# Cross-attention block on one core: products with V by PSUM bank between scores, two output tiles, fewer and larger transfers

## The chip, the cores and the metric

One core of a Trainium2 chip runs the whole kernel in one launch. The metric is the device time of an execution in microseconds. Where a profile is read, one profiled execution of the same program is meant; its span runs from the first to the last instruction.

## The reference

A transformer decoder block on x of 2 x 1024 x 256, 16 heads of 16 channels, in float32:

```
xn1 = layernorm(x)*g1 + be1;  x = x + (causal_attention(xn1, xn1) @ W1 + b1)
xn2 = layernorm(x)*g2 + be2;  x = x + (attention(xn2, ctx) @ W2 + b2)      # ctx: 2 x 77 x 256
xn3 = layernorm(x)*g3 + be3;  out = x + (relu(xn3 @ Wf1 + bf1) @ Wf2 + bf2)  # hidden 1024
scores = q.k / 16**-0.5 = 4 q.k;  attention = softmax(scores) @ v
```

The scores are multiplied by 4, not divided, so the softmax is steep, and the kernel keeps q and k to about float32 precision although it multiplies them in bfloat16.

## The kernel before

**Stages.** Layer norm, projections to Q, K and V in four chunks of 512 rows (the setup); causal self attention; W1, second norm, Q of the cross attention; cross attention over 77 keys; W2, third norm and the feed-forward part.

**Groups.** Heads are handled four at a time. A group g (0 to 7) is four heads of one batch element; every attention stage runs over eight groups. Q and K are split into three bfloat16 parts (high, middle, low), stored to DRAM (L426) and loaded again as a stack of 96 rows: six blocks of 16 channels, Q parts 0,0,0,1,1,2 against K parts 0,1,2,0,1,0 (`QP`, `KP`), so that one matmul sums the six products. `load_blocks` (L428) issues one transfer of 16 channels x 4 heads x 1024 positions (128 KB) per block: twelve a group in self attention, six in cross. Self attention has three stack buffers, cross five. `load_stacks(g)` waits until the scores of the group that used the buffer before are issued, so in the loop the load for group g+2 is issued as group g starts.

**Softmax.** The running order first computes all scores of a group without a shift ("chunks", L954), 512 columns at a time in three PSUM banks, and VectorE takes their row maxima (L1194). GpSimd splits the negated maxima into three bfloat16 parts (L630), TensorE turns them to rows (L977), VectorE copies them to `shift_t` (L1207), and SyncE moves them in three transfers to three more rows of the Q stack (`load_shift`, L456; K has ones there). Then the scores are computed again with 99 rows (`score`, L992), in "units" of up to 512 columns of one head in three more banks; ScalarE takes the exponential (L779) into one of three probability slots; GpSimd zeroes what lies above the diagonal (`mask`, L647).

**Products with V.** A group's keys come in six steps (key tiles 0, 1, 2, 3, then 4 and 5, then 6 and 7; one step of 77 keys in cross). After the last unit of a step, TensorE runs the whole product of the step before (`product`, L1009): for each key tile, each of the two PSUM banks of the output (512 positions each) and each head, 32 columns of weights: 16 of V, 16 of ones, whose rows become the sums of the softmax. `v_group` holds V in this layout for three groups. After a group's last product ScalarE copies the 128 x 1024 output to `out_t` (L783), a single tile, so the copy waits until the transfers that read the copy before have landed.

**Division.** SyncE moves the sums (`pack_sums`, L389) and the heads (`pack_heads`, L397, one transfer a head) out of `out_t`. For every second group VectorE inverts the sums (L1222), SyncE stores them to DRAM (L469) and spreads them over the channels (L479), and VectorE multiplies the heads (L1231).

**What sets the order.** `Attention.order` (L109) writes one list of operations by hand-set positions: units of scores, products, chunks 1.35 groups ahead (2.3 in cross), shifts 0.12 after a group's last chunk. TensorE runs the list in order; ScalarE, VectorE, GpSimd and SyncE walk the same list and do their part of each entry, so each is in order too. `moves` puts the packs, the inversion, the store, the spread and the division at units of the next group, `load_at` the loads. SyncE issues all transfers but one on one queue. In the setup its order is: stores of units 0 to 17 with the loads of group 0 and, after unit 11, of group 1 between them, then the load of group 2, then a wait for all stores, then the loop, which begins with the first shift. Unit u and unit u+4 use the same buffer of `parts`, so ScalarE's first part of unit u+4 (L751) waits for the store of unit u. In cross, loads 0 and 1, then 2 and 3, follow the stores of Q parts; load 4 follows a wait for all of them.

```
752                  act.wait_ge(parts_out[u % 4], parts_landed(u - 4))
785                  at_least(act, s.sums_in, 16 * g)
786                  at_least(act, s.heads_in, 16 * GH * g)
1221                 dve.wait_ge(s.sums_in, 16 * (g + 1))
```

Of the kernel before, what the change touches and what calls it, by code (L numbers as in the profile page):

```python
# [44 lines left out]
ROWS = D * len(QP)  # L45
ROWS_S = ROWS + PARTS
# [16 lines left out]
class Attention:  # L63
# [8 lines left out]
    def __init__(self, causal, keys, buffers, lead, gap, rows):  # L72
# [14 lines left out]
        self.units = [(ui, h, k) for ui, (_, width) in enumerate(self.steps)  # L87
                      for h in range(GH) for k in range(-(-width // BANK))]
# [11 lines left out]
        if causal:  # L100
            ends = [max(u for u, (ui, _, _) in enumerate(self.units) if ui == step) for step in (1, 1, 1, 3)]
            self.moves = dict(zip(("inverted", "stored", "spread", "divided"), ((1, u) for u in ends)))
            self.moves["packed"] = (1, 2 * GH)
        else:
            self.moves = {"packed": (2, 2), "inverted": (2, 5), "stored": (2, 5), "spread": (2, 7), "divided": (3, 6)}
        self.load_at = list(range(2 * len(QP))) if causal else list(range(len(QP)))
        self.order(lead, gap, rows)

    def order(self, lead, gap, rows):  # L109
# [27 lines left out]
        for g in range(NG):  # L137
            for u, (ui, h, k) in enumerate(self.units):
# [3 lines left out]
                if u + 1 == len(self.units) or self.units[u + 1][0] != ui:  # L142
                    if ui:
                        self.pe.append(("product", g, ui - 1))
                    elif g:
                        self.pe.append(("product", g - 1, self.n_steps - 1))
        for _, what in stream:
            use(what)
        self.pe.append(("product", NG - 1, self.n_steps - 1))
        self.use_at = {what: i for i, what in enumerate(self.uses)}  # L150

# [4 lines left out]
    def unit_index(self, g, ui):  # L156

        return g * len(self.units) + sum(u[0] < ui for u in self.units)
# [14 lines left out]

    def masks(self, g, ui):

        return self.kt * g + sum(len(pieces) for pieces, _ in self.steps[:ui + 1])
# [23 lines left out]
def build(nc, x, w_qkv, w_ctx, w_mid, w_f1, w_f2, ctx_t, cols, rows, out):  # L200
# [10 lines left out]
    with ExitStack() as ctx:  # L211
# [37 lines left out]
        v_group = sb("v_group", [P, 3, TILES, GH, 32])  # L249
        out_t = sb("out_t", [P, T])  # L250
# [79 lines left out]
        class Sems:  # L330
            def __init__(self, pre, a):
# [12 lines left out]
                self.sums_in, self.heads_in = s("sums_in"), s("heads_in")  # L344
# [44 lines left out]
        def pack_sums(eng, s, g):  # L389

            eng.wait_ge(s.out_copied, g + 1)
# [3 lines left out]
                          out_t[D::2 * D, :].rearrange("h (s c) -> h s c", c=sums.shape[1])).then_inc(s.sums_in, 16)  # L395

        def pack_heads(eng, s, g):  # L397

            eng.wait_ge(s.out_copied, g + 1)
# [9 lines left out]
        def _(sp):  # L409
# [18 lines left out]
            def load_blocks(src, dst, which, gs, arrived, lo=0, hi=None, blks=range(len(QP))):  # L428
                for blk in blks:
                    sp.dma_start(dst[blk * D:(blk + 1) * D, :, lo:hi],  # L430
                                 src[which[blk], gs, :, lo:hi].rearrange("g (h d) t -> d (g h) t", d=D))\
# [11 lines left out]
            def load_stacks(a, s, g, blks=range(2 * len(QP))):  # L443
# [3 lines left out]
                q_blks = [b for b in blks if b < len(QP)]  # L447
                load_blocks(q_dram if a.causal else qc_dram, q_stack[:, par, :, :], QP, slice(g, g + 1), s.q_in[par],
                            blks=q_blks)
                if a.causal:  # L450
                    load_blocks(k_dram, k_self[:, par, :, :], KP, slice(g, g + 1), s.q_in[par],
                                blks=[b - len(QP) for b in blks if b >= len(QP)])

            def attention(a, s, lo, hi=None):

                def load_shift(g):  # L456
                    sp.wait_ge(s.max_read, a.use_at["shift", g] + 1)
                    for k in range(PARTS):
                        n = GH * TILES
                        dst = q_stack[ROWS + k:ROWS + k + 1, g % a.nb, :, :]  # L460
                        sp.dma_start(dst.rearrange("o h (i t) -> o (h i) t", t=P), shift_t[k * n:(k + 1) * n, :])\
                            .then_inc(s.shift_in[g % a.nb], 16)
# [19 lines left out]
                for op, *what in a.pe[lo:hi]:  # L482
                    if op == "m" and a.uses[what[0]][0] == "shift":
                        load_shift(a.uses[what[0]][1])
                    if op == "score" and a.behind("packed", *what) is not None:
                        pack_sums(sp, s, a.behind("packed", *what))
                        pack_heads(sp, s, a.behind("packed", *what))
# [9 lines left out]
                    if op == "score" and what[0] and what[1] in a.load_at:  # L497
# [3 lines left out]
                        if a.causal and what[0] == NG - 2 and blk < len(KP):  # L501
# [4 lines left out]
                if hi is None:  # L506
                    if not a.causal:
                        pack_sums(sp, s, NG - 2)
                        pack_heads(sp, s, NG - 2)
                    pack_heads(sp, s, NG - 1)  # L510
# [43 lines left out]
        def _(pool):  # L554
# [60 lines left out]
            def attention(a, s, lo=0, hi=None):  # L615
                def set_v(g):
# [4 lines left out]
                    if a.causal:  # L621
                        at_least(pool, s.pv, a.n_steps * (g - 2))
                        src = v_self[:, g, :, :].rearrange("p i (h d) -> p i h d", d=D)
                        dst = v_group[:, g % 3, :, :, 0:D]
                    else:
                        src = v_ctx[:, :, :].rearrange("p g (h d) -> p g h d", d=D)
                        dst = v_group[0:S_CTX, 0, :, :, 0:D]
# [45 lines left out]
            made(pool.memset(v_group[:, :, :, :, D:32], 1.0))  # L673
# [37 lines left out]
            pool.wait_ge(S2.pv, CROSS.n_steps * NG)  # L711
# [10 lines left out]
        def _(act):  # L722
# [48 lines left out]
            def attention(a, s):  # L771
                def exp(g, u):
                    ui, h, k = a.units[u]
                    unit, width = len(a.units) * g + u, a.unit_width(u)
                    if u == 0 or a.units[u - 1][0] != ui:

                        at_least(act, s.pv, a.n_steps * g + ui - P_SLOTS + 1)
# [5 lines left out]
                def copy_out(g):  # L783
                    act.wait_ge(s.pv, a.n_steps * (g + 1))
                    at_least(act, s.sums_in, 16 * g)
                    at_least(act, s.heads_in, 16 * GH * g)
                    nc.scalar.activation(out_t[:, :], out_region, ACT.Copy).then_inc(s.out_copied, 1)
# [580 lines left out]
```

## Time and profile before

| | us |
|---|---|
| median of 2 runs (602.48 to 603.69) | 603.09 |
| the profiled execution | 602.05 |
| its span | 600.2 |
| TensorE matmul busy | 507.5 |
| VectorE busy | 331.9 |
| ScalarE busy | 317.6 |
| GpSimd busy | 185.4 |

Busy time is the union of an engine's instructions; matmuls are pipelined, so a busy TensorE is not one at its peak. PE is TensorE's matmul, PEld its weight load, DVE VectorE, ACT ScalarE, POOL GpSimd, SPq the queue of SyncE, which issues transfers. `L966` is a line of the kernel.

### The profile page before, as it was taken

The numbers are of one execution on the slowest core, as the hardware profiler recorded it, in microseconds if no ns is written. First come the engines' busy times: TensorE is split into PE (matmuls) and PEld (weight loads), VectorE is DVE, ScalarE is ACT, GpSimd is POOL, SyncE is SP. The second block draws the span as 40 slices with busy tenths as digits, with TensorE's granted clock in tenths as the row PEclk, the third lists the DMA queues.
The fourth block names the chain that finished last, engine by engine and source line by source line (L and its number), as shares of the span: only waits on it lengthen the run. The fifth ranks groups of instructions, "written<-read, shape, count | busy, mean of one in ns | idle before, by whom it ended". The sixth has DMA issues, their size and how long they took to land.

```text
span 600.2 us, 8878 instructions
## 1 busy us (share of the span) xinstructions
PE 507.5 (85%) x3296; PEld 294.7 (49%) x3296; DVE 331.9 (55%) x645; ACT 317.6 (53%) x614; POOL 185.4 (31%) x288
## 2 busy tenths in 40 slices
PE   1598876999999999899989776749788858999887
PEld 1485652444433444344334344424333447988877
DVE  3165985778876878787733037534431446263340
ACT  3684411776864776577666632235544645354460
POOL 2497950132221132123222532304123254030200
PEclk9998995999997999899999889766655869999999
DMA  8145965043443435346405145964733320101001
GB/s 277 57 146 171 195 150 95 1 64 63 73 91 47 80 64 102 54 73 31 60 4 159 21 146 100 174 110 72 125 63 70 67 56 1 36 1 36 19 17 36
DMA packets 41547, 48.13 MB, mean 80 GB/s; under 512 B 13728, under 2 KB 29856, under 8 KB 41504
## 3 DMA queue, kind: packets, MB, share of 16 engines
q1 hardware_dynamic: 41368, 47.53, 38.7%
q8 instruction: 26, 0.43, 0.4%
q14 instruction: 17, 0.14, 0.1%
q10 hardware_dynamic: 136, 0.03, 0.0%
HBM read 30.66 MB, written 12.03 MB: 71 GB/s over the span
## 4 chain that ended last, share of the span: by engine, by line
PE 60%; DMA 11%; DVE 9%; ACT 8%; SPq 4%; issue 3%; POOL 2%; ACTq 0%; DVEq 0%
PE ps L1028 12%; PE ps L914 11%; PE ps L1003 11%; PE ps L966 9%; PE ps L1115 8%; DMA stacks<-shift_t 6%; DVE max_a L1194 5%; PE ps L898 4%; ACT arena_p L779 3%; DMA recips<-recip_rows 2%; SPq L430 2%; PE ps L988 2%; PE ps L970 2%; DVE max_b L1194 2%; DMA recip_rows<-sums 1%
## 5 line engine op out<-in xcount | busy, mean ns | idle before, releaser
L779 ACT ACTIVATE arena_p<-ps 128x512 f32<-128x512 f32 (+4 forms) x416 | 190.2, 550 | 110.5 <-PE ps L1003 108.6
L1194 DVE TENSOR_REDUCE max_a<-ps 128x1 f32<-128x512 f32 (+4 forms) x280 | 159.7, 620 | 54.9 <-PE ps L966 38.4
L1003 PE MATMUL ps<-stacks 99*128 99x512 bf16 (+2 forms) x448 | 151.4, 372 | 26.1 <-DMA stacks<-shift_t 18.1
L966 PE MATMUL ps<-stacks 96*128 96x77 bf16 (+4 forms) x640 | 144.6, 302 | 14.8 <-DVE max_a L1194 10.7
L966 PEld LDWEIGHTS ps<-stacks 96*128 96x128 bf16 x640 | 59.0, 111 | 82.3 <-DVE max_a L1194 40.0
L1028 PE MATMUL ps<-arena_p,v_group 128*32 128x512 f32 (+4 forms) x896 | 97.7, 557 | 0.5 <-POOL arena_p L652 0.5
L652 POOL TENSOR_SCALAR_AFFINE_SELECT arena_p<-arena_p 128x512 f32<-128x512 f32 x64 | 39.9, 635 | 169.6 <-ACT arena_p L779 169.6
L1003 PEld LDWEIGHTS ps<-stacks 99*128 99x128 bf16 (+1 forms) x448 | 45.9, 108 | 90.2 <-ACT arena_p L779 39.5
L1194 DVE TENSOR_REDUCE max_b<-ps 128x1 f32<-128x384 f32 (+3 forms) x88 | 52.4, 634 | 17.8 <-PE ps L970 17.8
L1174 DVE TENSOR_TENSOR xs<-ps,xs 128x512 f32<-128x512 f32 x24 | 16.4, 689 | 63.3 <-PE ps L914 43.6
L914 PE MATMUL ps<-wf2r,hid_r 128*128 128x256 f32 x384 | 47.1, 284 | 4.9 <-DVE hid_r L1307 3.8
L970 PE MATMUL ps<-maskb,identb 128*128 128x128 bf16 x256 | 50.9, 225 | 0.0
L597 POOL TENSOR_TENSOR xs<-xs,row 128x256 f32<-128x256 f32 x48 | 39.3, 852 | 33.3 <-DVE xn L1149 33.3
L914 PEld LDWEIGHTS ps<-wf2r,hid_r 128*128 128x128 f32 x384 | 46.4, 192 | 6.0 <-DVE hid_r L1307 4.5
L848 ACT ACTIVATE hid_r<-ps,col 128x512 fp32r<-128x512 f32 x32 | 22.0, 688 | 51.2 <-PE ps L1115 48.6
L1115 PE MATMUL ps<-xn_r,wf_high 128*128 128x512 f32 x128 | 41.6, 408 | 6.9 <-DVE xn_r L1300 6.9
L1028 PEld LDWEIGHTS ps<-arena_p,v_group 128*32 128x32 f32 (+1 forms) x896 | 24.3, 115 | 37.5 <-issue 31.4
L1307 DVE TENSOR_TENSOR hid_r<-arena_p,hid_r 128x512 fp32r<-128x512 f32 x32 | 27.8, 870 | 23.7 <-ACT arena_p L851 23.6
L868 PE MATMUL ps<-identf,xn 128*128 128x128 f32 x96 | 17.4, 338 | 25.9 <-ACT xn L808 11.5
L606 POOL TENSOR_TENSOR parts<-arena_p,parts 128x512 bf16<-128x512 f32 (+1 forms) x26 | 29.2, 1149 | 25.2 <-ACT parts L760 25.1
L1157 DVE SCALAR_TENSOR_TENSOR arena_p<-ps,col,parts 128x512 f32<-128x512 f32 (+1 forms) x26 | 18.4, 718 | 30.5 <-ACT parts L753 30.4
L1115 PEld LDWEIGHTS ps<-xn_r,wf_high 128*128 128x128 f32 x128 | 25.1, 199 | 13.4 <-issue 7.8
(70 smaller groups left out, 508.3 us busy)
## 6 DMA issues: line engine op xcount, KB each, us to landing
stacks<-qc_parts SPq DMA_DIRECT2D x48, 128.0 KB, 4.3
stacks<-q_parts SPq DMA_DIRECT2D x42, 128.0 KB, 4.5
stacks<-k_parts SPq DMA_DIRECT2D x42, 128.0 KB, 4.8
arena_h<-out_t SPq DMA_DIRECT2D x64, 64.0 KB, 2.4
recips<-recip_rows SPq DMA_DIRECT2D x8, 512.0 KB
q_parts<-parts SPq DMA_DIRECT2D x8, 384.0 KB, 2.6
k_parts<-parts SPq DMA_DIRECT2D x8, 384.0 KB, 2.8
qc_parts<-parts SPq DMA_DIRECT2D x8, 384.0 KB, 2.6
```

What stands on the lines that cost most here:

```text
L597: ins = pool.tensor_tensor(xt, xt, row[:, r, :], ALU.add)
L606: pool.tensor_tensor(p[:, 2, :], rest[:, u % 4, 0:width], p[:, 1, :], ALU.subtract)\
L652: pool.affine_select(out=blk, in_=blk, compare_op=ALU.is_ge, fill=0.0, base=0, pattern=[[0, GH], [1, P]], channel_multiplier=-1).then_inc( ...
L779: nc.scalar.activation(probs[0:a.kp, a.probs_slot(g, ui), h, k * BANK:k * BANK + width], ps[0:a.kp, unit % S_BANKS, 0:width], ACT.Exp, sca ...
L914: ins = nc.tensor.matmul(acc[:, j, :], lhs_t(k, j), rhs(k), start=(k == 0), stop=(k == n_k - 1))
L966: ins = nc.tensor.matmul(m_bank(use)[:, o:o + w], q_stack[0:ROWS, g % a.nb, h, t * P:(t + 1) * P], k_rows(ROWS, g, h, s0, s0 + w), start=T ...
L970: ins = nc.tensor.matmul(m_bank(use)[:, o + w - P:o + w], identb[:, :], maskb[:, :], start=False, stop=True)
L1003: ins = nc.tensor.matmul(ps[0:keys, unit % S_BANKS, lo - k * BANK:hi - k * BANK], k_rows(ROWS_S, g, h, i * P, i * P + keys), q_stack[:, g ...
L1028: ins = nc.tensor.matmul(out_region[32 * h:32 * h + 32, lo:hi], v, probs[0:a.kp, slot, h, o:o + hi - lo], start=(i == 0), stop=last, skip_ ...
L1115: ins = nc.tensor.matmul(ps[:, 2 + u % 4, :], wf1r[hw][:, kc, f * P:(f + 1) * P], xn_r[:, hx, k % 2, kc, :], start=(i == 0), stop=(i == le ...
L1194: nc.vector.tensor_reduce(dst, m_bank(use)[:, 0:nh * w].rearrange("p (h w) -> p h w", h=nh), AX.X, ALU.max).then_inc(s.max_read, 1)
L1307: nc.vector.tensor_tensor(hid_r[:, LO, f, :], full[:, (U_H + u) % 2, :], hid_r[:, HI, f, :], ALU.subtract).then_inc(hid_low, 1)
```

## The change

- **Products.** A step's product is cut into pieces: for the first four steps one per output bank (the bank that needs no mask first), for the step of tiles 4 and 5 one per tile, for the last one piece. In self attention that makes 11 pieces for 6 products. The pieces stand at the middle and the end of the next step's units (`product_at`). In cross the units run bank by bank instead of head by head, and each bank's piece follows half a group later.
- **Output.** `out_t` has two tiles; in cross each half is copied when its bank is done. `v_group` shrinks from three groups to two. V and ones alternate by column, so heads are the even rows of the output, sums the odd ones.
- **Transfers.** The four heads of a group go in one transfer instead of four; the three shift rows in one instead of three. Weights and biases of Q and K are reordered on the host so that a group's rows run by channel, then head; a channel's four heads are then 8 KB in one piece of DRAM, and the six blocks of a stack are loaded in runs of 3, 2 and 1 blocks: six transfers a group in self attention, three in cross. The first group of self attention is still loaded by blocks and halves, and so is K of cross.

```diff
+Q_RUNS = [(0, 0, 3), (3, 1, 2), (5, 2, 1)]
+K_RUNS = [(0, 0, 3), (3, 0, 2), (5, 0, 1)]
...
+            self.units = [(0, h, k) for k in range(T // BANK) for h in range(GH)]
...
+        for ui, (tiles, _) in enumerate(self.steps):
+            if len(tiles) == 1:
+                self.pieces += [(ui, [(0, bank)]) for bank in ((1, 0) if causal else (0, 1))]
+            elif ui + 1 < self.n_steps:
+                self.pieces += [(ui, [(n, 1)]) for n in range(len(tiles))]
+            else:
+                self.pieces.append((ui, [(n, 1) for n in range(len(tiles))]))
...
+            for n, (ui, _) in enumerate(self.pieces):
+                to = (ui + 1) % self.n_steps
+                half, end = (first[to] + first[to + 1]) // 2, first[to + 1] - 1
+                alone = sum(p[0] == ui for p in self.pieces) == 1
+                late = n > 0 and self.pieces[n - 1][0] == ui or alone
+                self.product_at.setdefault(end if late and not alone else half, []).append((ui + 1 == self.n_steps, n))
+        else:
+            self.product_at = {2 * GH - 1: [(0, 0)], GH - 1: [(1, 1)]}
+        self.n_copies = 1 if causal else 2
...
-        v_group = sb("v_group", [P, 3, TILES, GH, 32])
-        out_t = sb("out_t", [P, T])
+        v_group = sb("v_group", [P, 2, TILES, GH, 32])
+        out_t = sb("out_t", [P, 2, T])
...
-            for h in range(GH):
-                eng.dma_start(heads_out[r0 + h * D:r0 + (h + 1) * D, g // 2, :],
-                              out_t[2 * D * h:2 * D * h + D, :]).then_inc(s.heads_in, 16)
+            eng.dma_start(heads_out[r0:r0 + GW, g // 2, :],
+                          out_t[0::2, g % 2, :])\
+                .then_inc(s.heads_in[g % 2], 16)
...
+            def load_run(src, dst, g, arrived, blk, part, n, same):
+                rows_of = src[part:part + (1 if same else n), g, :, :].rearrange("p (d h) t -> p d (h t)", d=D)
+                sp.dma_start(dst[blk * D:(blk + n) * D, :, :].rearrange("p h t -> p (h t)"),
+                             rows_of.to_broadcast([n, D, GH * T]) if same else rows_of).then_inc(arrived, 16)
...
+                for n in runs:
+                    if n < len(Q_RUNS):
+                        load_run(q_dram if a.causal else qc_dram, q_stack[0:ROWS, par, :, :], g, s.q_in[par],
+                                 *Q_RUNS[n], True)
+                    elif a.causal:
+                        load_run(k_dram, k_self[0:ROWS, par, :, :], g, s.q_in[par], *K_RUNS[n - len(Q_RUNS)], False)
...
-                    for k in range(PARTS):
-                        n = GH * TILES
-                        dst = q_stack[ROWS + k:ROWS + k + 1, g % a.nb, :, :]
-                        sp.dma_start(dst.rearrange("o h (i t) -> o (h i) t", t=P), shift_t[k * n:(k + 1) * n, :])\
-                            .then_inc(s.shift_in[g % a.nb], 16)
+                    sp.dma_start(q_stack[ROWS:ROWS_S, g % a.nb, :, :].rearrange("k h (i t) -> k (h i) t", t=P),
+                                 shift_t[:, :]).then_inc(s.shift_in[g % a.nb], 16)
...
-                        at_least(pool, s.pv, a.n_steps * (g - 2))
+                        at_least(pool, s.pv, a.n_pieces * (g - 1))
...
+                    act.wait_ge(s.pv, a.n_pieces * g + (n + 1) * a.n_pieces // a.n_copies)
+                    if n == 0:
+                        at_least(act, s.sums_in[g % 2], 16 * (g // 2))
+                        at_least(act, s.heads_in[g % 2], 16 * (g // 2))
...
+                        masked = [tiles[m][0] for m, bank in parts_of if tiles[m][1] // BANK == bank]
+                        pe.wait_ge(s.exps, a.unit_index(g, ui + 1))
+                        if masked:
+                            pe.wait_ge(s.masked, a.kt * g + masked[-1] + 1)
...
+        "w_qkv": np.concatenate([by_channel(flat("Wq_s")), by_channel(flat("Wk_s")), flat("Wv_s")], 1),
```

## Rows read from the trace of the kernel before

**Rows 1.** Page of the profile, part 4: the chain of waits, by engine.
```profile
PE 60%; DMA 11%; DVE 9%; ACT 8%; SPq 4%; issue 3%; POOL 2%; ACTq 0%; DVEq 0%
```

**Rows 2.** Stretches: length, busy us (instructions) per engine, granted clock, transfers' share, GB/s.
```profile
...
128.12:156.15 28.03, 27.97 (x229) 12.33 (x233) 22.54 (x41) 20.06 (x46) 6.69 (x14) 1.00 0.44 68
156.15:189.80 33.65, 31.05 (x229) 13.29 (x233) 24.58 (x43) 20.38 (x46) 6.69 (x14) 0.90 0.40 74
...
305.50:338.60 33.10, 28.26 (x205) 11.29 (x204) 8.41 (x27) 21.44 (x49) 9.69 (x16) 1.00 0.25 73
...
391.90:486.25 94.35, 73.47 (x420) 33.78 (x420) 35.60 (x87) 49.38 (x84) 22.33 (x49) 0.63 0.46 78
```

**Rows 3.** Issues of transfers: count, KB each, median us from issue to landing.
```profile
stacks<-q_parts SPq DMA_DIRECT2D x42, 128.0 KB, 4.5
...
recips<-recip_rows SPq DMA_DIRECT2D x8, 512.0 KB
...
sums<-out_t SPq DMA_DIRECT2D x14, 16.0 KB
```

**Rows 4.** Transfers from 174.4 to 178.9, one spread: packets, and share of 16 engines.
```profile
DMA packets 136, 0.52 MB, mean 117 GB/s; under 512 B 8, under 2 KB 8, under 8 KB 136
...
q1 hardware_dynamic: 136, 0.52, 45.3%
```

**Rows 5.** Transfers from 315.9 to 316.4, one move of sums.
```profile
DMA packets 68, 0.02 MB, mean 33 GB/s; under 512 B 68, under 2 KB 68, under 8 KB 68
```

**Rows 6.** Transfers from 320 to 321, weights: packets, MB, share of 16 engines.
```profile
q1 hardware_dynamic: 96, 0.39, 98.5%
```

**Rows 7.** Timeline of SyncE's queue, 60 to 94: start, us, line, what.
```profile
64.03 3.47 SPq L430 DMA_DIRECT2D stacks<-q_parts  x6
...
77.89 0.38 SPq L426 DMA_DIRECT2D q_parts<-parts  x1
...
86.93 2.83 SPq L430 DMA_DIRECT2D stacks<-q_parts  x6
```

**Rows 8.** Timeline of ScalarE, unit 16; in brackets the idle time before.
```profile
82.01 0.39 ACT L753 ACTIVATE parts<-ps,col 128x154 bf16<-128x154 f32 x1 [6.88 <-PE ps L898]
```

**Rows 9.** Timeline of TensorE, the first score.
```profile
99.75 0.61 PE L1003 MATMUL ps<-stacks 99*128 99x512 bf16 x1 [5.29 <-DMA stacks<-shift_t]
```

**Rows 10.** Timeline of TensorE in group 5, the first chunk of group 7.
```profile
267.97 0.22 PE L966 MATMUL ps<-stacks 96*128 96x128 bf16 x1
```

**Rows 11.** Timeline of SyncE's queue in group 2, the sums of group 1.
```profile
163.45 0.61 SPq L394 DMA_DIRECT2D sums<-out_t  x1
```

**Rows 12.** Timeline of VectorE in group 2, the reciprocal of these sums.
```profile
167.28 0.54 DVE L1222 RECIPROCAL sums<-sums 128x64 f32<-128x64 f32 x1
```

**Rows 13.** Timeline of SyncE's queue, the first loads of cross attention.
```profile
358.76 6.57 SPq L430 DMA_DIRECT2D stacks<-qc_parts  x12
...
376.08 5.83 SPq L430 DMA_DIRECT2D stacks<-qc_parts  x12
```

**Rows 14.** Timeline of TensorE, the first score of cross group 1.
```profile
403.18 0.65 PE L1003 MATMUL ps<-stacks 99*77 99x512 bf16 x1 [6.05 <-DMA stacks<-shift_t]
```

**Rows 15.** Chain of waits in order of time, 392 to 486: start, us, what.
```profile
408.76 3.57 PE ps L1028 x16
...
427.24 3.57 PE ps L1028 x16
...
453.51 6.97 DMA stacks<-shift_t
...
478.18 2.53 DMA arena_h<-out_t
```

**Rows 16.** Waits from 305.5 to 338.6: us in total, times, longest.
```profile
ACT arena_p L779 <- PE ps L1003: 11.0, 8, 2.8
```

**Rows 17.** Chain of waits in order of time, 128 to 190: two products.
```profile
133.45 0.79 PE ps L1028 x16
...
138.42 1.85 PE ps L1028 x16
```

More of the change, by code:

```diff
@@ L104, in __init__ @@
         else:
-            self.moves = {"packed": (2, 2), "inverted": (2, 5), "stored": (2, 5), "spread": (2, 7), "divided": (3, 6)}
-        self.load_at = list(range(2 * len(QP))) if causal else list(range(len(QP)))
+            self.moves = {"packed": (2, 1), "inverted": (2, 5), "stored": (2, 5), "spread": (2, 7), "divided": (3, 6)}
+        self.load_at = list(range(2 * len(Q_RUNS))) if causal else list(range(0, 2 * len(Q_RUNS), 2))
         self.order(lead, gap, rows)
@@ L141, in order, with first_unit, pieces_to @@
                 self.pe.append(("score", g, u))
[L142 to L146, printed above, removed]
+                for lag, n in self.product_at.get(u, []):
+                    if g >= lag:
+                        self.pe.append(("product", g - lag, n))
         for _, what in stream:
             use(what)
-        self.pe.append(("product", NG - 1, self.n_steps - 1))
+        self.pe.append(("product", NG - 1, self.n_pieces - 1))
         self.use_at = {what: i for i, what in enumerate(self.uses)}
+    def first_unit(self, ui):
+        return sum(u[0] < ui for u in self.units)
+    def pieces_to(self, step):
+        g, ui = divmod(step, self.n_steps)
+        return self.n_pieces * g + sum(p[0] <= ui for p in self.pieces)
     def unit_width(self, u):
@@ L156, in unit_index @@
     def unit_index(self, g, ui):
-        return g * len(self.units) + sum(u[0] < ui for u in self.units)
+        return g * len(self.units) + self.first_unit(ui)
     def behind(self, what, g, u):
@@ L343, in __init__ @@
                 self.out_copied = s("out_copied")
-                self.sums_in, self.heads_in = s("sums_in"), s("heads_in")
+                self.sums_in = [s(f"sums_in{p}") for p in range(2)]
+                self.heads_in = [s(f"heads_in{p}") for p in range(2)]
                 self.recips_done = s("recips_done")
@@ L485, in attention @@
                     if op == "score" and a.behind("packed", *what) is not None:
[L486 to L487 removed]
+                        pack_sums(sp, a, s, a.behind("packed", *what))
+                        pack_heads(sp, a, s, a.behind("packed", *what))
                     if op == "score" and a.behind("stored", *what) is not None:
@@ L500, in attention @@
                             load_stacks(a, s, what[0] - 1 + a.nb, [blk])
-                        if a.causal and what[0] == NG - 2 and blk < len(KP):
+                        if a.causal and what[0] == NG - 2:
                             sp.wait_ge(S1.scores, len(a.units) * (NG - 2))
@@ L793, in attention @@
                         exp(*what)
-                    if op == "score" and a.step_end(*what) == 0 and what[0]:
-                        copy_out(what[0] - 1)
+                    if op == "score" and a.causal and a.step_end(*what) == 0 and what[0]:
+                        copy_out(what[0] - 1, 0)
+                    if op == "score" and not a.causal and what[1] % GH == GH - 1 and what[0]:
+                        copy_out(what[0] - 1, what[1] // GH)
                 if not a.causal:
                     copy_norm(2 * NCH)
-                copy_out(NG - 1)
-                pack_sums(act, s, NG - 1)
+                for n in range(a.n_copies):
+                    copy_out(NG - 1, n)
+                pack_sums(act, a, s, NG - 1)
             def apply_norm(k):
@@ new lines, in product @@
+                    for m, bank in parts_of:
+                        i, q0, w, off = tiles[m]
+                        lo, hi = max(q0, BANK * bank), BANK * (bank + 1)
+                        last = i == a.kt - 1 or a.causal and bank == 0 and i == 3
+                        for h in range(GH):
+                            v = v_group[0:a.kp, g % 2, i, h, :] if a.causal else v_group[0:a.kp, 0, g, h, :]
+                            o = off + lo - q0
+                            ins = nc.tensor.matmul(out_region[32 * h:32 * h + 32, lo:hi], v,
+                                                   probs[0:a.kp, slot, h, o:o + hi - lo],
+                                                   start=(i == 0), stop=last, skip_group_check=True)
@@ L1220, in invert_sums @@
                         return
-                    dve.wait_ge(s.sums_in, 16 * (g + 1))
+                    for p in range(2):
+                        dve.wait_ge(s.sums_in[p], 16 * (g // 2 + 1))
                     nc.vector.reciprocal(sums[:, :], sums[:, :]).then_inc(s.recips_done, 1)
@@ L1228, in divide_heads @@
                     dve.wait_ge(s.recips_in, 16 * (g // 2 + 1))
-                    dve.wait_ge(s.heads_in, 16 * GH * (g + 1))
+                    for p in range(2):
+                        dve.wait_ge(s.heads_in[p], 16 * (g // 2 + 1))
                     o = heads_out[:, g // 2, :]
```

112 lines of the change are left out of this document (54 added, 58 removed).

## The prediction

> **What bounds the kernel now.** I read the chain of waits first: matmuls hold 60% of it, transfers 11% [rows 1]. The busy table by stretches, cut at the starts of the head groups, says where a gain can lie [rows 2]. A self-attention group without a normalisation (128.12 to 156.15) takes 28.03 us, of which TensorE is busy 27.97 and VectorE 22.54: both nearly full. Group 2, which inverts and spreads the row sums of group 1, takes 33.65. Group 7 (305.50 to 338.60) has no chunks left and TensorE idles 5 us of 33. Cross attention (391.90 to 486.25) has TensorE busy 73 of 94 us at a granted clock of 0.63, between its two levels. So products can gain in group 7, transfers in the stretches where something waits for a landing. I sum against the profiled execution, 602.05 us (span 600.2), 1 us below the median 603.09.
>
> **The loads, the part that decides.** Twelve transfers of 128 KB a group become three runs for Q and three for K: blocks 0 to 2 (48 rows of 8 KB), 3 to 4 (32 rows), 5 (16 rows). Bytes stay. The source of a run is written as 3, 2 or 1 parts times 16 rows; before, every load had 16 rows on both sides. How a transfer is shared among the 16 DMA engines is the question. The list of issues gives a landing time for the old loads, and none for the spread of reciprocals and the sums [rows 3]. In its own window the spread shows 136 packets: 128 of 4 KB and 8 small ones, the completion marks [rows 4]. Its source is 8 rows, each copied to 16 partitions; its receiving side has 128 rows. The sums show 68: 64 pieces of 256 B and 4 marks; their source is 4 rows, their receiving side 64 [rows 5]. So the work went to as many engines as the slowest dimension of the source has entries, though the receiving side would divide by 16. A run of three then goes to 3 engines, a run of two to 2.
>
> No row shows which engines. I take the same first ones each time, as the plainest reading, and keep the other case as a rival. The Trainium skill (DMA: Bandwidth & Descriptors, section "Why a DMA increments its semaphore by 16 and not by 1") says the count is the largest up to 16 that divides the slowest dimension of both sides, and that on this queue they are the lowest-numbered engines; rows 4 and 5 agree on the count, no run so far shows the numbers, and by it the sum is the one below rather than the 592 of the third rival.
>
> The first engine then carries 128 + 128 + 8 KB for Q and the same for K: 528 KB a self group, 264 KB a cross group. Prices per engine: weights, 0.39 MB in 98.5% of 16 engine-us, 24.7 GB/s [rows 6]; the spread, 0.52 MB in 45.3% of 72 engine-us, 16 GB/s [rows 4]. That makes a self load L = 22 to 34 us, half in cross. The slow price came with 117 GB/s moved together [rows 4]; three engines at the fast one need 74, so it should not bind them fully: I take 24. Whatever is issued later waits for that engine, since each transfer that uses all 16 has a share on it.
>
> Step by step, in brackets the values for 22 and 34:
> - **Setup.** Group 1's load is issued at 64.03 and now ends near 65.5 + L. The store of unit 12 (77.89) lands behind it. ScalarE's first part of unit 16 reuses that buffer and waits for it (82.01 now [rows 8]), so it moves to 66 + L; group 2's load follows 4.9 us later (86.93 now [rows 7]) and ends at 72.5 + 2L; the first shift is queued behind, landing at 73 + 2L = 121 instead of 99.75, where TensorE already waits for it [rows 9]: +21 (17, 41).
> - **Groups 1, 3, 5.** The load of group g+2 is issued when group g starts, and the first chunk of g+2 stands 18.5 us later (267.97 in the group that starts at 249.44 [rows 10]). It lands at about 2.5 + L, and TensorE waits in order, its scores behind the chunk: L - 16 = 8 each, +24 (18, 54).
> - **Groups 2 and 4.** The sums of g-1 are issued 7.3 us into the group (163.45 [rows 11]), after the load; they land at about L + 3. VectorE takes the reciprocal at 11.1 now (167.28 [rows 12]) and would stand there until then, with all later chunk maxima behind it, and TensorE three banks later. L - 8, less 3 us for banks and VectorE's slack: 13 each, +26 (22, 46). Group 6 loads no run.
> - **Cross start.** Four loads, issued at 358.76 and 376.08 [rows 13], take 2L on the first engine; the stores of the last Q parts land behind them, SyncE waits for those before it issues load 4, and the shift of group 1 lands after it, at 363 + 2.5L = 423 instead of 403.18 [rows 14]: +20 (15, 45). Loads 5 to 7 then pace three groups: L/2 = 12 against 9.2 now, half the way between two product rows that stand two groups apart, 408.76 and 427.24 [rows 15]: +8 (5, 23).
>
> **What the change gives.** SyncE: six load issues instead of twelve, one shift instead of three, one head pack instead of four, at 0.5 to 0.6 us each [rows 7, 11]; in the loop this lies beside other work. In cross the shift wait of 6.97 us [rows 15], one of two, loses about 3 us of issues ahead of it: -6 (0, -8). The shift receives into 3 rows, so it too goes to 3 engines, 32 pieces each; the sums' 16 each fit in 0.5 us [rows 5], so it lands up to 0.5 us later, which is inside the landing times above. The heads, 64 rows on both sides, keep 16 engines. With two output tiles ScalarE's last copy no longer waits for the previous heads (2.53 us [rows 15], and three issues): -4. Products: ScalarE waits 11 us for scores in group 7 [rows 16] while whole products run; halves let it go on through about half of that: -5 (0, -8). Against it each piece has its own start: 1.85 us for 1024 columns and 0.79 for 384 [rows 17] give 0.15 us beside 1.66 ns a column, and there are 11 pieces instead of 6 in 8 groups: up to +6 where TensorE is full, mostly hidden in the waits above: +2. In groups 1 to 6 I give the order no gain, TensorE being full there. A piece waits for the exponentials of its whole step, as a product did, but half a step later than these are due; what stands behind it on TensorE are scores that ScalarE wants, with up to three finished ones in store. Free: the V copy with gaps lies on GpSimd, busy 6.7 of 28 us in such a group [rows 2]; two V buffers suffice, since the last product of g-1 now precedes the copy for g+1; the regrouped weights are columns in another order.
>
> **Sum:** 21 + 24 + 26 + 20 + 8 - 6 - 4 - 5 + 2 = +86: 602 + 86 = 688. With 22 all through: 664; with 34 and no gain but the copy's: about 802.
>
> **Rivals.**
> - *All 16 engines (0.08), the other side, faster.* The 48 or 32 receiving rows might set the split. Then L is near 6 us, far under the 18.5 and 9.2 us that hide it, and the gains stand alone, with 4 us in setup (six load issues, 2.83 us [rows 7], and two shift issues): -6 - 4 - 5 - 4 + 2 = -17, 585. It decides once L is under 16. Against it: the spread, whose 128 rows did not set it. The Trainium skill (the same page, section "Bandwidth") says larger batches come nearer the peak; rows 4 show 117 GB/s for 512 KB and rows 6 390 GB/s for weights, so size alone does not carry it here; by that rule it would be 585.
> - *Few engines, others each time (0.05).* Runs go side by side, L is 5 to 8 us, hidden; shifts wait a little: 592.
> - *Few engines, mostly hidden (0.12).* Fast price, and the loop's slack swallows the stalls of groups 1 to 5; only setup and cross show: 602 + 17 + 15 + 5 - 15 = 624.
> - *The forecast (0.75): 688.*
>
> **Numbers.** About 2%, 12 us, is what a measurement of this kernel can tell. Faster by more: the first rival and a third of the second, 0.10; within: the rest of the second and the edge of the third, 0.05; slower: 0.85. The range of the likeliest is 650 to 775; 8 times in 10 for all cases: from 630, just above the mostly hidden case, to 775, three quarters of the way from 688 to 802.
>
> **What would show it.** Loads in runs of three and two have no landing time in the issue list; a window of one Q load shows 3 + 2 + 16 marks; the first score starts near 121; a wait of TensorE for a Q or K load appears, and VectorE's reciprocal waits over 10 us for the sums in groups 2 and 4. Wrong if runs land within 8 us, or the first score comes before 100: then 585. If GB/s in a load's stretch lies under 50, the slow price holds, near 790.

## The result, and the profile after

The changed kernel takes 734.78 us, median of 11 runs (731.07 to 738.70); the kernel before, on the same chip, 603.18 us (10 runs). The ratio is 1.2207 with a 95% interval of 1.2156 to 1.2258: slower, 132 us. The profiled execution has a span of 732.7 us against 600.2, so the two traces differ by 132.5 us; all sums below are made on the spans.

Read first, as in [rows 1], the chain of waits by engine and then by line (page, part 4), of the changed kernel:

```profile
PE 44%; DMA 35%; ACT 6%; DVE 5%; POOL 5%; issue 2%; SPq 1%; ACTq 0%; DVEq 0%
DMA stacks<-k_parts 10%; DMA stacks<-shift_t 10%; PE ps L1082 8%; PE ps L1053 8%; DMA sums<-out_t 8%; PE ps L961 8%; PE ps L1016 7%; PE ps L1169 6%; DMA stacks<-qc_parts 3%; PE ps L945 2%; DMA q_parts<-parts 2%; DVE max_a L1248 2%; ACT arena_p L819 2%; PE ps L1038 2%; POOL stacks L735 1%
```

Transfers held 11% of the chain, now 35%. The stack loads themselves have 13% (`k_parts`, `qc_parts`); the shifts (24 KB each), the sums (16 KB each) and a store have 20%. The shifts and the sums are small; most of them, and the store, are late because they stand behind the loads. The issues of transfers (columns as in [rows 3]) give a first hint:

```profile
arena_h<-out_t SPq DMA_DIRECT2D x16, 256.0 KB, 7.5
recips<-recip_rows SPq DMA_DIRECT2D x8, 512.0 KB
...
stacks<-q_parts SPq DMA_DIRECT2D x7, 384.0 KB
stacks<-k_parts SPq DMA_DIRECT2D x7, 384.0 KB
...
stacks<-k_parts SPq DMA_DIRECT2D x7, 128.0 KB
```

A run of three has no landing time, as the spread of reciprocals has none; the heads, on all 16 engines, have one. This is no more than a hint, since the run of one block, 16 rows on both sides, has none either beside the others. The number of engines is counted from the small packets, one completion mark for each engine of a transfer, in a window that holds one group's six loads (156.0 to 185.0):

```profile
DMA packets 383, 1.88 MB, mean 65 GB/s; under 512 B 125, under 2 KB 125, under 8 KB 189
...
arena_h<-out_t SPq DMA_DIRECT2D x1, 256.0 KB, 21.6
```

The move of sums makes 68 small packets [rows 5], the heads 16 marks; 41 are left for six loads, and 3 + 2 + 16 twice is 42. (The window of group 2's loads, 198.0 to 227.0, has 126 small packets, which leaves 42.) Six loads on 16 engines each would leave 96.

That these are the same engines each time, and not other ones, is seen in the heads. They are 64 pieces of 4 KB, four for each of 16 engines, issued at 163.98 in this window; they landed after 21.6 us, against 5.2 to 5.4 in e2 below. Transfers from 164.0 to 168.5:

```profile
DMA packets 108, 0.40 MB, mean 88 GB/s; under 512 B 34, under 2 KB 34, under 8 KB 86
```

86 - 34 = 52 of the 64 pieces moved here: the share of 13 engines. The last 12 are the share of three: four moved between 172 and 176, eight between 180 and 185. So the transfers do not queue one behind the other as wholes. Three engines are held by the loads, and the rest go on. Near the end of the load (window 182.5 to 184.0) the queue's line (packets, MB, share of 16 engines) is

```profile
q1 hardware_dynamic: 8, 0.05, 7.3%
```

One engine of 16 is 6.25%: at the last about one engine is still at work.

The stretches, cut at the starts of the groups (columns as in [rows 2]): groups 1 and 2, which answer to the first two of [rows 2], group 7, and cross attention from the first score of its group 1:

```profile
157.00:198.20 41.20, 31.23 (x226) 13.21 (x225) 23.39 (x40) 21.16 (x45) 6.81 (x15) 0.88 0.17 47
198.20:247.10 48.90, 31.18 (x226) 12.24 (x225) 24.83 (x42) 21.16 (x45) 6.79 (x15) 0.83 0.18 50
...
406.80:437.80 31.00, 26.19 (x188) 10.04 (x184) 6.07 (x21) 21.27 (x46) 10.71 (x18) 1.00 0.26 77
...
526.01:617.18 91.17, 70.76 (x370) 29.06 (x370) 32.13 (x77) 46.57 (x84) 21.17 (x43) 0.57 0.27 69
```

The same cuts of group 1 and of this part of cross attention before:

```profile
129.90:157.90 28.00, 27.94 (x226) 12.32 (x225) 22.54 (x40) 20.07 (x45) 6.66 (x15) 1.00 0.43 68
...
403.18:486.25 83.07, 68.23 (x379) 30.61 (x379) 31.64 (x77) 44.82 (x76) 21.13 (x44) 0.62 0.43 75
```

Groups 1 and 2 grew from 28.0 and 33.7 to 41.20 and 48.90. In group 1 TensorE is idle for 10.0 of the 41.2 us, where it was idle for 0.06; and its 226 matmuls, busy 27.94 us before, are now busy 31.23. So the idle time costs again afterwards: 13.2 = 9.9 + 3.3. The extra busy time lies right behind the stall, which ends at 184.91:

```profile
184.91:191.00 6.09, 6.09 (x37) 3.51 (x38) 3.03 (x5) 2.25 (x6) 0.64 (x1) 0.53 0.01 3
191.00:198.20 7.20, 7.20 (x60) 2.65 (x59) 5.10 (x10) 4.78 (x10) 1.54 (x3) 1.00 0.02 5
```

After 9 us without matmuls the granted clock is 0.53 over the next 6.1 us, near the lower of its two levels (1.2 and 2.4 GHz), and then 1.00 again.

The timeline (start, us, engine, line, what; in brackets the idle time before and what ended it) shows the five places where the chain waits, one engine after the other: ScalarE's first part of unit 16 [rows 8], the first score [rows 9], the first chunk of group 3, the reciprocal of the sums of group 1 moved to group 2 [rows 12], and the first score of cross group 1 [rows 14]:

```profile
92.75 0.39 ACT L791 ACTIVATE parts<-ps,col 128x154 bf16<-128x154 f32 x1 [18.22 <-DMA q_parts<-parts]
...
126.43 0.61 PE L1053 MATMUL ps<-stacks 99*128 99x512 bf16 x1 [19.24 <-DMA stacks<-shift_t]
...
184.91 0.26 PE L1016 MATMUL ps<-stacks 96*128 96x128 bf16 x1 [9.27 <-DMA stacks<-k_parts]
...
225.72 0.55 DVE L1277 RECIPROCAL sums<-sums 128x64 f32<-128x64 f32 x1 [16.95 <-DMA sums<-out_t]
...
526.01 0.65 PE L1053 MATMUL ps<-stacks 99*77 99x512 bf16 x1 [12.45 <-DMA stacks<-shift_t]
```

### The profile page after: what moved, and what is told of

It reads as the page before. It is cut to its first block, busy times and chain, and to the rows that moved or that the text cites. A ratio compares the mean times of both kernels' runs of the same rounds, so it can differ in the third digit from the quotient of the medians.

```text
span 732.7 us, 8817 instructions
## 1 busy us (share of the span) xinstructions
PE 524.0 (72%) x3296; PEld 292.4 (40%) x3296; DVE 338.0 (46%) x645; ACT 326.0 (44%) x622; POOL 187.2 (26%) x288
## 4 chain that ended last, share of the span: by engine, by line
PE 44%; DMA 35%; ACT 6%; DVE 5%; POOL 5%; issue 2%; SPq 1%; ACTq 0%; DVEq 0%
DMA stacks<-k_parts 10%; DMA stacks<-shift_t 10%; PE ps L1082 8%; PE ps L1053 8%; DMA sums<-out_t 8%; PE ps L961 8%; PE ps L1016 7%; PE ps L1169 6%; DMA stacks<-qc_parts 3%; PE ps L945 2%; DMA q_parts<-parts 2%; DVE max_a L1248 2%; ACT arena_p L819 2%; PE ps L1038 2%; POOL stacks L735 1%
## 5 line engine op out<-in xcount | busy, mean ns | idle before, releaser
L819 ACT ACTIVATE arena_p<-ps 128x512 f32<-128x512 f32 (+4 forms) x416 | 198.1, 537 | 236.7 <-PE ps L1053 233.3
L1248 DVE TENSOR_REDUCE max_a<-ps 128x1 f32<-128x512 f32 (+4 forms) x280 | 163.8, 622 | 150.2 <-PE ps L1016 100.5
L1016 PE MATMUL ps<-stacks 96*128 96x77 bf16 (+4 forms) x640 | 148.4, 312 | 80.4 <-DVE max_b L1248 31.2
L1053 PE MATMUL ps<-stacks 99*128 99x512 bf16 (+2 forms) x448 | 153.9, 379 | 59.7 <-DMA stacks<-shift_t 52.3
L1016 PEld LDWEIGHTS ps<-stacks 96*128 96x128 bf16 x640 | 60.7, 116 | 168.7 <-issue 71.4
L1082 PE MATMUL ps<-arena_p,v_group 128*32 128x512 f32 (+4 forms) x896 | 110.9, 577 | 1.6 <-POOL arena_p L690 1.2
L1020 PE MATMUL ps<-maskb,identb 128*128 128x128 bf16 x256 | 52.9, 231 | 0.0
L915 PE MATMUL ps<-identf,xn 128*128 128x128 f32 x96 | 16.6, 326 | 25.7 <-ACT xn L855 11.6
L791 ACT ACTIVATE parts<-ps,col 128x512 bf16<-128x512 f32 (+1 forms) x26 | 17.0, 663 | 39.2 <-PE ps L945 19.7
L1082 PEld LDWEIGHTS ps<-arena_p,v_group 128*32 128x32 f32 (+1 forms) x896 | 19.5, 113 | 32.3 <-issue 21.1
```

The costliest lines, as they stand in the source:

```text
L819: nc.scalar.activation(probs[0:a.kp, a.probs_slot(g, ui), h, k * BANK:k * BANK + width], ps[0:a.kp, unit % S_BANKS, 0:width], ACT.Exp, sca ...
L1016: ins = nc.tensor.matmul(m_bank(use)[:, o:o + w], q_stack[0:ROWS, g % a.nb, h, t * P:(t + 1) * P], k_rows(ROWS, g, h, s0, s0 + w), start=T ...
L1020: ins = nc.tensor.matmul(m_bank(use)[:, o + w - P:o + w], identb[:, :], maskb[:, :], start=False, stop=True)
L1053: ins = nc.tensor.matmul(ps[0:keys, unit % S_BANKS, lo - k * BANK:hi - k * BANK], k_rows(ROWS_S, g, h, i * P, i * P + keys), q_stack[:, g ...
L1082: ins = nc.tensor.matmul(out_region[32 * h:32 * h + 32, lo:hi], v, probs[0:a.kp, slot, h, o:o + hi - lo], start=(i == 0), stop=last, skip_ ...
L1248: nc.vector.tensor_reduce(dst, m_bank(use)[:, 0:nh * w].rearrange("p (h w) -> p h w", h=nh), AX.X, ALU.max).then_inc(s.max_read, 1)
```

## The experiments

Three questions are asked. Are the loads in runs the loss? Is it the number of engines, and the bytes on the first of them, rather than the size of a transfer? And what do the products, the two tiles and the fewer issues give or cost once the loads are out of the way? Ratios are to the kernel before on the same chip, with 95% intervals.

**e3_runs_only.** The kernel before, with the runs and the weights by channel alone.

```diff
+Q_RUNS = [(0, 0, 3), (3, 1, 2), (5, 2, 1)]
+K_RUNS = [(0, 0, 3), (3, 0, 2), (5, 0, 1)]
...
+            rows_of = src[part:part + (1 if same else n), g, :, :].rearrange("p (d h) t -> p d (h t)", d=D)
```

> The kernel before with the runs of 3, 2 and 1 blocks alone (and the reordered weights they need); products, single output tile, four head transfers and three shifts as before. Theory 1: nearly the whole loss, 740 us, 725 to 760, a little above the changed kernel since the single output tile also waits for heads behind the loads. Rival (the order of products or the two tiles carry part of the loss): under 690.

Measured: 723.45 us, ratio 1.2005 (1.1942 to 1.2068), span 721.6. The runs alone lose 121 of the 132.5 us, with the same waits (the chunk of group 3 waits 24.67 us on the chain for its load, 24.90 in the changed kernel). It was expected at 725 or more, a little above the changed kernel; it came out 11 us below, so the rest of the change costs something beside slow loads and saves nothing.

**e1_blocks.** The changed kernel with loads block by block again, 16 rows of 8 KB each.

```diff
-Q_RUNS = [(0, 0, 3), (3, 1, 2), (5, 2, 1)]
+Q_RUNS = [(b, part, 1) for b, part in enumerate(QP)]
...
```

> The changed kernel, but every stack is loaded block by block again: twelve (cross six) transfers of 16 rows of 8 KB, 16 rows on both sides. Theory 1 (the runs sit on 3 and 2 engines, always the same first ones, and that is the whole loss): all transfers have a landing time again and the time falls to 590 us, 580 to 602. Rival (pieces of 8 KB in place of 2 KB, or the order of products, is what is slow): it stays above 700.

Measured: 608.55 us, ratio 1.0095 (1.0053 to 1.0138). Undoing the runs takes back 126 us, with pieces of 8 KB as in the runs, so the size of the pieces is not the loss. What is left of the change costs about 1%, where 590 us, a gain, was expected.

**e2_runs16.** The changed kernel with the same three runs, same bytes and same rows received, but the loops of the source in another order: 16 channels outermost, 3, 2 or 1 parts inside. A run's rows stand channel by channel in the stack, and so do those of the loads that stay block by block.

```diff
...
-    rows_of = src[...].rearrange("p (d h) t -> p d (h t)", d=D)
-    ... rows_of.to_broadcast([n, D, GH * T])
+    rows_of = src[...].rearrange("p (d h) t -> d p (h t)", d=D)
+    ... rows_of.to_broadcast([D, n, GH * T])
```

> The changed kernel with the same three runs, bytes and 8 KB pieces, but the rows of a run stand channel by channel (channel slowest, block within it), so that the slowest dimension of the source has 16 entries instead of 3 or 2. Theory 1: the runs spread over 16 engines, landing times appear, 585 us, 575 to 598, a few us under the block loads because fewer are issued. Rival (a transfer of 384 KB is slow as such, or its waits come from elsewhere): above 700.

Measured: 600.28 us, ratio 0.9964 (0.9925 to 1.0002), 134 us below the changed kernel, by the order of two dimensions; that is above the 598 expected at most, for the reason that e4 and e9 show. The issues now have landing times, and a window that holds one group's loads and the same sums and heads (129.7 to 150) has 180 small packets, 6 x 16 + 68 + 16:

```profile
stacks<-q_parts SPq DMA_DIRECT2D x7, 384.0 KB, 5.1
stacks<-k_parts SPq DMA_DIRECT2D x7, 384.0 KB, 7.6
```

```profile
DMA packets 439, 1.89 MB, mean 93 GB/s; under 512 B 180, under 2 KB 180, under 8 KB 244
```

**e12_runs2.** The changed kernel with each run of three cut into one of two and one of one: four loads instead of three for each stack. The first engine then has 128 + 8 + 128 + 8 = 272 KB a stack, where it had 264.

```diff
+Q_RUNS = [(0, 0, 2), (2, 0, 1), (3, 1, 2), (5, 2, 1)]
+K_RUNS = [(0, 0, 2), (2, 2, 1), (3, 0, 2), (5, 0, 1)]
...
```

> The changed kernel with each run of three cut into a run of two and one of one block: runs of 2, 1, 2, 1 blocks on 2, 16, 2, 16 engines, 272 KB instead of 264 on the first engine for Q, same bytes. Theory 1 with only the first engine's bytes counting: 735 us as measured, up to 740. Theory 1 with a slower price where three engines write at once (its first ten us moved at under 25 GB/s an engine): a self load drops from about 26 to 22 us and the time to 700, 690 to 715. Rival (each transfer picks other engines): under 620.

Measured: 731.49 us, ratio 1.2161 (1.2092 to 1.2229): as the changed kernel within 0.5%. So a run of two and a run of three do not lie on different engines beside each other: the time goes with the bytes on the first engine. That two engines instead of three write at once bought next to nothing: from the first load's issue (154.08) to the release of the chunk (181.61) it is 27.5 us, 28.6 in the changed kernel. In a window of one group's loads (155.0 to 185.0) 156 small packets are 68 + 16 and 2 x (2 + 16 + 2 + 16):

```profile
DMA packets 414, 1.88 MB, mean 63 GB/s; under 512 B 156, under 2 KB 156, under 8 KB 220
```

**e4_products.** The changed kernel with block loads, four head transfers and three shift transfers: products, output tiles and V alone, with the weights by channel.

```diff
...
+            for h in range(GH):
+                eng.dma_start(heads_out[r0 + h * D:r0 + (h + 1) * D, g // 2, :], ...)
...
+                    for k in range(PARTS):
+                        dst = q_stack[ROWS + k:ROWS + k + 1, g % a.nb, :, :]
...
```

> The changed kernel with block loads, four head transfers and three shift transfers: what is left of the change is the pieces of products, their places and the two output tiles. Prediction's terms: -5 in the last self group, -4 at the end of cross, +2 for starts of pieces: 596 us, 588 to 604. Rival (pieces cost their 0.15 us each with nothing to hide them): 604 to 612.

Measured: 611.17 us, ratio 1.0152 (1.0099 to 1.0206). What is left does not gain, it costs. A group without a normalisation takes 29.4 us (129.12 to 158.54) instead of 28.0. Whether that is the cutting or the place is told apart by three kernels, all with the loads of e2:

**e9_split, e7_whole, e10_moved.** The cut products, all pieces at the end of the next step (e9); whole products there, as before (e7); whole products in the middle of the step (e10). Cross attention as in the change.

```diff
e9:  -  ...setdefault(end if late and not alone else half, [])
     +  ...setdefault(end, [])
e7:  +  if causal: self.pieces.append((ui, [(n, bank) for ...]))      # whole
e10: as e7, with  ...setdefault(half, [])
```

> e2_runs16 with the products cut as there, but all pieces of a step put together at the end of the next step, where the whole product stood. Theory A1 (each cut costs, wherever it stands: a new start of four column groups and a semaphore): 596 to 601, group 29 us or more. Theory A2 (the place among the scores costs: TensorE changes between full and quarter width more often): 589, group 28.0 to 28.3.

> e2_runs16 with the products of self attention whole again and at their old places (after the last unit of the next step); two output tiles, cross attention and the transfers as in e2_runs16. An undisturbed self group took 28.0 us before and 29.4 in e2_runs16. Theory A (cutting costs about 0.28 us a piece, 5 pieces a group, 8 groups): the group is back at 28.0 and the time 11 us under e2_runs16, 589 us, 585 to 593. Theory B (the two tiles or the V layout with gaps slow the group): 29.4 and 600 as in e2_runs16.

> e2_runs16 with whole products in self attention, each at the middle of the next step's units instead of the end. Theory A1 or A2 (number of changes between scores and products counts): six changes as before, 589, group 28.0. Rival (the middle is a bad place, because ScalarE's three finished units run out there): 595 or more, waits of ScalarE for scores grow above the 8 us of a group before.

Measured: e9 590.05 (ratio 0.9819, 0.9761 to 0.9877), e7 589.84 (0.9802, 0.9750 to 0.9855), e10 608.29 (1.0130, 1.0070 to 1.0190). Cutting is free; the middle is the bad place, and a whole product there is worse than half of one. The theory by which the cut itself, its starts, costs is refuted. So is the theory that the number of changes between scores and products costs: e10 has as few as e7. Group 1 of each (stretches, columns as in [rows 2]), e9 first, then e2, then e10:

```profile
128.90:157.00 28.10, 28.04 (x227) 12.41 (x226) 22.54 (x40) 20.07 (x45) 6.83 (x15) 1.00 0.39 69
```

```profile
129.80:159.20 29.40, 28.70 (x227) 11.88 (x226) 23.09 (x40) 20.85 (x45) 6.76 (x15) 1.00 0.35 65
```

```profile
130.20:160.00 29.80, 27.97 (x226) 12.41 (x225) 22.65 (x41) 20.80 (x46) 6.81 (x14) 1.00 0.34 65
```

With the pieces at the end TensorE is busy for all but 0.06 us; with a product in the middle it is idle for 0.7 and 1.8. In group 2, which normalises, the three kernels take 28.7, 30.4 and 33.6 us. The waits of ScalarE and VectorE in the same stretch (line waited for: us in total, times, longest) of e9 and then of e10:

```profile
ACT arena_p L820 <- PE ps L1054: 8.0, 7, 2.0
...
DVE max_a L1249 <- PE ps L1017: 1.2, 1, 1.2
```

```profile
ACT arena_p L823 <- PE ps L1057: 11.4, 10, 2.5
DVE max_a L1252 <- PE ps L1020: 7.4, 5, 2.2
```

In e2 these two waits are 8.5 and 3.2 us. ScalarE and VectorE run dry behind the product. TensorE then waits 0.7 us, in e2 and in e10, for a bank that ScalarE has not yet freed; in e10 another 1.0 us of its idle time is the product itself, waiting for the mask on GpSimd. In which order these waits hand on within a step was not followed further.

**e8_runs16_only, e13_three_shifts.** What e7 gains: the loads alone on the kernel before (e8, the loads of e2 and nothing else), and e7 with three shift transfers instead of one (e13, the lines shown under e4).

> The kernel before with nothing of the change but the loads in runs of 3, 2 and 1 blocks and the weights by channel, each run written so that the source's slowest dimension has 16 entries. Theory P (the loads are the whole loss of the change and give something once they are spread over 16 engines): 4 us less in setup as in e2_runs16, and the group that normalises loses some waits behind twelve starts: 592 us (585 to 600). Rival R (what e7_whole gains comes from the two output tiles, the single shift and the single head transfer, not from the loads): 601 us (598 to 605), the setup's gain given back at the first shift.

> e7_whole with the shift rows in three transfers again instead of one. Theory P (fewer issues on SyncE are what the change gives): each shift of cross attention and setup lands 1.0 to 1.2 us later, some 5 of them waited for: 595 us (592 to 598). Rival R (one shift transfer writes 3 rows and goes to 3 engines, three transfers of one row go to 16, so each gains in pieces what it loses in issues): 589 us (586 to 591).

Measured: e8 592.33 us, ratio 0.9776 (0.9698 to 0.9855); e13 591.79, ratio 0.9799 (0.9755 to 0.9843). Both equal e7 within their intervals, which are 0.4 to 0.8% wide on each side. The loads, spread over 16 engines, are the whole gain that can be seen; two output tiles, the single head transfer and the single shift together give nothing beyond that. For the shift, the 591.79 us lie between the ranges of the two theories, but the kernel before ran 3 us longer on that chip; by the ratio e13 is e7, as the rival said. Of e8's gain, groups 2 and 4 hold the most: 33.65 [rows 2] and 31.6 us before, 28.8 and 28.7 now. In group 2 the inverted sums landed in DRAM 1.5 us after the issue of their store, before 3.7. Before, four of the twelve loads were issued right ahead of that store (167.35 to 169.34); in e8 the last of six is issued by 160.5. That this is the cause was not tested by itself. Group 2 of e8:

```profile
158.50:187.30 28.80, 28.05 (x227) 12.36 (x226) 24.30 (x42) 20.17 (x45) 6.76 (x15) 1.00 0.46 84
```

e7, e8, e9 and e13 beat both kernels by about 2% to the one before and 20% to the changed one; none of the four can be set above the others.

## Why the prediction was right, and where its sizes were off

**The mechanism** stands: few engines, set by the slowest dimension of the source, and the same first engine for all. e2 shows the first half by the order of the dimensions alone; e12 and the heads, of which 13 engines moved their share in the first 4.5 us and three did not, show the second. The Trainium skill (DMA: Bandwidth & Descriptors, section "Why a DMA increments its semaphore by 16 and not by 1") gives the count as the largest up to 16 that divides the slowest dimension of both sides; the marks, 42 by it for six loads and 41 in the window, 72 and 72 in e12, 96 and 96 in e2, agree. Which numbers the engines have no row shows. The signs named ahead came: no landing times, the marks, a first score near 121 (126.43), TensorE waiting for a load, the reciprocal waiting over 10 us (16.95 in group 2, 15.5 in group 4). The sign of the slow price, under 50 GB/s in a load's stretch, did not: from 156.5 to 184.5 it was 67 (the 47 in the row of group 1 is over the whole group). Two side sums of the prediction come out a little otherwise by its own terms, 666 where it has 664 and 807 where it has 802; the forecast does not change by it, and the top of the range would by 2 us.

**L was mis-sized.** Taken as 24 us, it is 26: group 1's first load was issued at 156.14 and the chunk that needs the last was released at 184.78, 28.6 us later, and the prediction's formula for this is 2.5 + L. With 26 the formulas give (predicted, with L = 26, measured by the starts of the groups):

| step | predicted | L = 26 | measured |
|---|---|---|---|
| setup, first score | +21 | +25 | +26.7 |
| groups 1, 3, 5 | +24 | +30 | +38.9 |
| groups 2 and 4 | +26 | +30 | +31.4 |
| cross start (last self copy to the scores of cross group 1) | +20 | +25 | +24.6 |
| rest of cross: pacing, shift waits, last copy | -2 | +1 | +8.1 |
| products, and groups 0, 6, 7 | -3 | -3 | +1.2 |
| third norm to the end | 0 | 0 | +1.5 |
| sum | +86 | +108 | +132.5 |

So L explains 22 of the 46.5 us that the sum fell short. That 735 still lies in the stated range is partly luck: the room up to 775 had been left for a slower engine, an L of up to 34, and was used by terms below for which no room had been left.

**The granted clock was left out** of groups 1, 3 and 5. The prediction counted the idle time alone, L - 16 = 10 with the right L, and TensorE was idle for 10.0, 9.7 and 10.4 us, exactly that. But before, these groups ran at 1.00; with a stall in it the mean granted clock of the group is 0.87 to 0.88, and the same matmuls take 30.7 to 31.2 us instead of 27.94: 9 us over three groups. Groups 2 and 4 were already at 0.90 and 0.95 before, and their matmuls lost only 0.1 and 2.0 us more; there the step was right.

**The gain of 6 at the shift waits of cross** did not come. Behind the first score of cross group 1 TensorE waits 10.7 us for shifts, where it waited 2.9, and two such waits still hold the chain for 7.89 and 7.33 us (6.97 [rows 15]). In e2, with the loads on 16 engines, they are 7.03 and 6.76: fewer issues ahead of a shift did not shorten them. Both stand right behind a spread of reciprocals and a transfer of heads (issued at 564.97 and 566.36, the shift at 566.92); that these hold it was not tested. TensorE is also busy 70.76 us there where it was 68.23, at a clock of 0.57 against 0.62.

**The products had the wrong sign.** The forecast was -5 for letting ScalarE go on through half a product in group 7, +2 for starts. The 11.0 us of waits for scores in [rows 16] were read over 33.1 us, of which the first 3.7 belong to group 6. Over group 7 itself, from its start to ScalarE's last copy (309.2 to 339.6 before, 406.8 to 437.8 now), it is, before and after:

```profile
ACT arena_p L779 <- PE ps L1003: 8.1, 7, 1.4
```

```profile
ACT arena_p L819 <- PE ps L1053: 7.4, 10, 2.2
```

So halves took 0.7 us off this wait, not half of 11, and the group took 31.0 us where it took 30.4. And in groups 1 to 6, where the order was given no cost, the place in the middle costs 0.7 us of idle and some slower issue, 1.4 us in each of groups 1, 3 and 5 of e2; in the changed kernel this cannot be told from the waits for loads. The step that failed is "I give the order no gain, TensorE being full there": full is where a place can lose most.

**The last copy** was -4. The wait of ScalarE for the heads before it, 19.6 us in all in cross, is gone, so the two tiles do what they were meant to; but from the first score of cross group 7 to the first feed-forward matmul it is 24.6 us after 25.7, -1.1: most of that wait lay beside what sets the end.

**The rival of 585 us** (all 16 engines) came off with the loads of e2, and e2 took 600: its own sum counted -5 + 2 for products that cost 6 to 10 (e2 less e9: spans 595.5 and 589.2, medians 600.28 and 590.05), and -6 at the shift waits. The Trainium skill (the same page, section "Bandwidth") says that larger transfers come nearer the peak. In e8, with six loads instead of twelve, 189 GB/s moved while the loads of group 2 ran (158 to 166), 177 before (157.3 to 162); in the changed kernel, with the same bytes in the same number of transfers as e8, 67. Here the number of engines came before the size.

## What to carry to other kernels

Before merging transfers, look at which loop is outermost on the source side: runs of 384 KB landed in 5 to 8 us with 16 entries there, with three a group's loads took 26, and turning two dimensions was worth 134 us. The count of small packets in a window tells it from a profile; a missing landing time in the list of issues is a reason to count. Price a stall of TensorE as the idle time plus what the granted clock takes from the matmuls behind it, and put products where a step ends, not among the scores that two other engines live on.

## What the hardware showed that was not expected

- The repeated dimension of a source counts like any other: the Q runs read one part three times, and with the repeat outermost they had three engines' marks, with the repeat inside 16.
- One engine took about 26 us for the 528 KB that fell to it in a group, 21 GB/s, between the 24.7 of [rows 6] and the 16 of [rows 4].
- A transfer of 256 KB on all 16 engines, issued behind such loads, landed after 21.6 us instead of 5.4, though 13 of the 16 engines had moved their share within 4.5 us: the latest engine holds the whole transfer.
- A stall of 9 us was followed by 6 us at a granted clock of 0.53, which lowered the group's mean from 1.00 to 0.88 and added a third to the price of its 10 us of idle time.
- One shift transfer of three rows and three of one row gave the same time (e7 and e13).
